# Beta as three bf16 parts for TensorE, and the scan loops of VectorE, ScalarE and GpSimd written out

## The edit

In the early part VectorE writes beta of each group also as three bf16 values that sum to it, and SyncE stores them to HBM. In the scan three loads bring the parts of a batch into a tile KB, and one bf16 product with a constant matrix of ones and zeros over 96 rows spreads and adds them, in place of an f32 product over 128 rows. The copy of beta within HBM is halved. The scan loops of VectorE, ScalarE and GpSimd become straight code with constant waits.

```diff
+                    def split_beta(n, u, value):
...
+                        dve.wait_ge(opb_ready, n + 1 + PRIMED)
+                        dve.wait_ge(parts_stored[u], value)
+                        beta = opb[:, u, :, BO:BO + P]
+                        nc.vector.tensor_copy(parts[:, u, :, 0], beta).then_inc(parts_step, 1)
...
+                        nc.vector.tensor_tensor(beta_in[:], beta, parts[:, u, :, 0], ALU.subtract).then_inc(parts_step, 1)
...
+                        nc.vector.tensor_copy(parts[:, u, :, 1], beta_in[:]).then_inc(parts_step, 1)
...
+                        nc.vector.tensor_tensor(parts[:, u, :, 2], beta_in[:], parts[:, u, :, 1],
+                                                ALU.subtract).then_inc(parts_ready, 1)
...
                         if again:
                             stage_rows(n + XS, u)
                             clear_slot(u)
+                        before = 1 - u % 2
+                        split_beta(n - 1, before,
...
                         dve.wait_ge(ksq_ready, n + 1)
...
+            def store_parts(sp, n, u):
+                sp.wait_ge(parts_ready, n + 2)
+                sp.dma_start(parts_d[ds(n * TG, TG)].rearrange("(j tp) b q f -> (tp b) j (q f)", tp=2),
...
+                    def load_beta_parts(b, v):
+                        for q in range(3):
+                            sp.dma_start(
+                                KB[TG * NB * q:TG * NB * q + TG * NB, v].rearrange("p (s f) -> p s f", f=P),
...
-                        nc.tensor.matmul(BETA, spread_b[X], KV[:, r // TG, r % TG].rearrange("p x f -> p (x f)"),
+                        nc.tensor.matmul(BETA, pick_step[0:PART_ROWS, r % TG], KB[0:PART_ROWS, r // TG, X * UNIT:X * UNIT + UNIT],
                                          start=True, stop=True).then_inc(beta_ps, 1)
...
-                    with pool.Fori(0, BODIES) as i:
+                    for i in range(BODIES):
                         body(i)
...
-                    body(0, True, False)
-                    with act.Fori(1, BODIES - 1) as i:
-                        body(i, False, False)
-                    body(BODIES - 1, False, True)
+                    for i in range(BODIES):
+                        body(i, i == 0, i == BODIES - 1)
...
-                    with dve.Fori(0, BODIES - 1) as i:
-                        body(i, False)
-                    body(BODIES - 1, True)
+                    for i in range(BODIES):
+                        body(i, i == BODIES - 1)
```

More of the change, by code:

```diff
@@ L27 @@
 U32 = mybir.dt.uint32
+BF16 = mybir.dt.bfloat16
 ds = bass.ds
@@ L31 @@
 PRIMED = 1
+PARTS_AHEAD = 16
 def early_fusion_kernel(nc, patches, wtok, idx, embs, wtxt, w_in, w_proj, b_beta, w_out,
-                        gate_w, w_down, w_up, up_b, down_b, iota8, consts, out):
+                        gate_w, w_down, w_up, up_b, down_b, iota8, consts, pick, out):
     IG, _, FK, GT = patches.shape
@@ L66, in early_fusion_kernel @@
     kvb_d = nc.dram_tensor("kvb_dram", [UA, T, SLOTS // 2, 3 * P], F32).ap()
-    beta_d = nc.dram_tensor("beta_dram", [UA, T, SLOTS // 2, P], F32).ap()
+    parts_d = nc.dram_tensor("parts_dram", [T, B, 3, P], BF16).ap()
+    beta_d = nc.dram_tensor("beta_dram", [NB, T, SLOTS // 2, P], F32).ap()
     keyT_d = nc.dram_tensor("keyT_dram", [NB, NB, NS, T, SLOTS], F32).ap()
@@ L91, in early_fusion_kernel @@
             "p2_read_act", "kn_ready", "kqT_read", "tanh_ready", "xt_ps", "xt_read", "sum_ready", "z_ready",
-            "opb_stored0", "opb_stored1", "kqT_stored0", "kqT_stored1", "sq_out0", "sq_out1")}
+            "opb_stored0", "opb_stored1", "parts_stored0", "parts_stored1", "kqT_stored0", "kqT_stored1", "sq_out0", "sq_out1")}
         with nc.Block() as block:
@@ L97, in _ @@
                     sp.sem_inc(s, PRIMED)
+                for u in range(2):
+                    sp.sem_inc(primed[f"parts_stored{u}"], PARTS_AHEAD)
         turns_dve, turns_pool = sem("turns_dve"), sem("turns_pool")
@@ L116, in early_fusion_kernel @@
         scan = whole.enter_context(ExitStack())
-        consts_sb, consts_in = sb(scan, "consts_sb", [P, 5, P]), sem("consts_in")
-        spread_v, spread_b, mask = consts_sb[:, 0, :], [consts_sb[:, 1 + X, :] for X in range(2)], consts_sb[:, 3, :]
-        by_place = consts_sb[:, 4, :]
+        consts_sb, consts_in = sb(scan, "consts_sb", [P, 3, P]), sem("consts_in")
+        spread_v, mask, by_place = (consts_sb[:, k, :] for k in range(3))
         KV = sb(scan, "KV", [P, 2, TG, XM, P])
@@ L127, in key_columns @@
             return held[:, at:at + 31 * KT_COL + 1:KT_COL]
+        parts_stored = [primed[f"parts_stored{u}"] for u in range(2)]
         kv_clear, kt_clear, zero_filled = sem("kv_clear"), sem("kt_clear"), sem("zero_filled")
         ops_in = [sem(f"ops_in{v}") for v in range(2)]
-        OPS_PER_BATCH = 16 * 28
+        OPS_PER_BATCH = 16 * 29
+        PART_ROWS = TG * 3 * NB
         def load_key_columns(sp, b, v):
@@ L152, in load_value_rows @@
                              ).then_inc(ops_in[v], 16)
[L153 to L156, removed]
         with ExitStack() as ctx:
@@ L178, in early_fusion_kernel @@
             beta_in = sb(ctx, "beta_in", [P, NT, P])
+            parts = wtok_sb[:].rearrange("p k d -> p (k d)").bitcast(BF16).rearrange(
+                "p (u j q f) -> p u j q f", u=2, j=NT, q=3)
             ksq = sb(ctx, "ksq", [P, NT, P])
@@ L215, in early_fusion_kernel @@
             compacted = sem("compacted")
+            parts_step, parts_ready = sem("parts_step"), sem("parts_ready")
+            PARTS_STORES = 16
             ksq_ready, kss_ready, beta_in_ready = sem("ksq_ready"), primed["kss_ready"], sem("beta_in_ready")
@@ L235, in store_columns @@
                              qT[:, u].rearrange("p g t s -> p g (t s)")).then_inc(kqT_stored[u], 16)
+            def store_parts(sp, n, u):
+                sp.wait_ge(parts_ready, n + 2)
+                sp.dma_start(parts_d[ds(n * TG, TG)].rearrange("(j tp) b q f -> (tp b) j (q f)", tp=2),
+                             parts[:, u].rearrange("p j q f -> p j (q f)")).then_inc(parts_stored[u], 16)
             def compact(sp, n, u):
                 sp.wait_ge(opb_stored[u], (n - u) * (STORES // 2) + STORES + PRIMED)
-                sp.dma_start(beta_d[:, ds(n * TG, TG)].rearrange("q t s f -> q (t s) f"),
-                             kvb_d[:, ds(n * TG, TG), :, BO:BO + P].rearrange("q t s f -> q (t s) f")).then_inc(
-                                 compacted, 16)
+                sp.dma_start(beta_d[:, ds(n * TG, TG)].rearrange("g t s f -> g (t s) f"),
+                             kvb_d[:, ds(n * TG, TG), :, BO:BO + P].rearrange("(g a) t s f -> a g (t s) f", a=2)[1]
+                             ).then_inc(compacted, 16)
             with nc.Block() as block:
@@ L256, in _, with stores @@
                     sp.dma_start(consts_sb[:], consts).then_inc(consts_in, 16)
-                    store(sp, 0, 0)
-                    store_columns(sp, 0, 0)
-                    with sp.Fori(0, NG // 2 - 1) as i:
+                    def stores(i):
                         for u in range(2):
@@ L263, in _ @@
                             compact(sp, i * 2 + u, u)
+                            store_parts(sp, i * 2 + u, u)
+                    store(sp, 0, 0)
+                    store_columns(sp, 0, 0)
+                    stores(0)
                     sp.wait_ge(zero_filled, 16)
@@ L266, in _ @@
                     load_value_rows(sp, 0, 0)
+                    with sp.Fori(1, NG // 2 - 1) as i:
+                        stores(i)
+                    store_parts(sp, NG - 2, 0)
                     sp.wait_ge(kt_clear, 1)
@@ L359, in text_evacuate @@
                                               ps[0:XK[2][1], 2 + j % 2, 2 * P:3 * P]).then_inc(xcatT_ready, 1)
+                    def split_beta(n, u, value):
+                        dve.wait_ge(patch_h, IG)
+                        dve.wait_ge(opb_ready, n + 1 + PRIMED)
+                        dve.wait_ge(parts_stored[u], value)
+                        beta = opb[:, u, :, BO:BO + P]
+                        nc.vector.tensor_copy(parts[:, u, :, 0], beta).then_inc(parts_step, 1)
+                        dve.wait_ge(parts_step, n * 3 + 5)
+                        nc.vector.tensor_tensor(beta_in[:], beta, parts[:, u, :, 0], ALU.subtract).then_inc(parts_step, 1)
+                        dve.wait_ge(parts_step, n * 3 + 6)
+                        nc.vector.tensor_copy(parts[:, u, :, 1], beta_in[:]).then_inc(parts_step, 1)
+                        dve.wait_ge(parts_step, n * 3 + 7)
+                        nc.vector.tensor_tensor(parts[:, u, :, 2], beta_in[:], parts[:, u, :, 1],
+                                                ALU.subtract).then_inc(parts_ready, 1)
                     def group(n, u, text, again, last):
@@ L377, in group @@
                             clear_slot(u)
+                        before = 1 - u % 2
+                        split_beta(n - 1, before,
```

(40 more changed lines are left out.)

## The computation

```python
beta = sigmoid((xf @ W_beta.T).reshape(T, batch, nb, n) + b_beta)
def step(S, inp):                       # S: batch x 4 blocks x 32 x 32
    logits_t, k_t, v_t, beta_t, q_t = inp
    ...                                 # uw: weights of the top 2 blocks, else 0
    kn = k_t / (norm(k_t) + 1e-06)
    delta = v_t - einsum('bnij,bnj->bni', S, kn)
    S_upd = tanh(beta_t[..., None] * S + delta[..., :, None] * kn[..., None, :])
    S_new = (1.0 - w) * S + w * S_upd
    Sq = einsum('bnij,bj->bni', S_new, q_t)
    ...
```

## The kernel as it stood

| what | value |
|---|---|
| time, median of 3 | 1785.73 us |
| profiled execution: its own time, its span | 1788.02 us, 1786.3 us |
| first and last start of new_state (L953), 288 of them | 398.0 us, 1511.4 us |
| busy in the span: PE, DVE, POOL, ACT | 90%, 77%, 65%, 47% |
| busy in 360 to 1610 us (1250 us): PE, DVE, POOL, ACT | 1157.63, 1096.71, 992.18, 555.53 us |
| granted TensorE clock in that stretch | 0.98 |
| beta spread (L868) in f32, TensorE busy | 296.0 us in 576 passes, 596 ns each |

### Profiler output for the unedited kernel

The page is one execution under the profiler, slowest core; times in us unless marked ns, Lnnn a source line. Parts: engine busy times, 40 slices in busy tenths (PEclk is TensorE's granted clock), DMA queues, the critical chain, the costliest instruction groups (busy, mean ns, idle before and its releaser), DMA issues. The chain is left out here.

```text
span 1786.3 us, 41272 instructions
## 1 busy us (share of the span) xinstructions
PE 1608.3 (90%) x13412; PEld 1073.4 (60%) x13557; DVE 1384.0 (77%) x2188; ACT 836.5 (47%) x1490; POOL 1169.7 (65%) x835
## 2 busy tenths in 40 slices
PE   7999999739999999999999999999999998697774
PEld 5666666426666666666666666666666665465773
DVE  3565655249999999999999999999999997576654
ACT  1555555414444444444444444444444444465666
POOL 6444440027888888888888888888888886662430
PEclk9999999869999999999999999999999998898997
DMA  3232322255545545655555465565546542430008
GB/s 127 60 82 80 87 74 87 77 119 109 88 110 112 97 105 107 120 93 112 115 94 102 101 120 98 110 114 105 104 100 113 97 100 61 129 96 12 1 1 212
DMA packets 176542, 171.14 MB, mean 96 GB/s; under 512 B 61557, under 2 KB 160368, under 8 KB 166788
## 3 DMA queue, kind: packets, MB, share of 16 engines
q1 hardware_dynamic: 168340, 165.77, 42.6%
q0 software_dynamic: 5120, 1.05, 0.7%
q10 hardware_dynamic: 2928, 2.25, 0.6%
HBM read 139.81 MB, written 44.02 MB: 103 GB/s over the span
## 5 line engine op out<-in xcount | busy, mean ns | idle before, releaser
L793 POOL TENSOR_TENSOR keep<-S,route 128x1024 f32<-128x1024 f32 x288 | 566.6, 1967 | 0.0
L790 POOL TENSOR_TENSOR decayed<-S,brep 128x512 f32<-128x512 f32 x288 | 374.7, 1301 | 215.1 <-DVE S L953 188.8
L884 PEld LDWEIGHTS ps<-delta,KV 16*128 16x128 f32 x4608 | 302.0, 185 | 263.3 <-issue 187.9
L818 ACT ACTIVATE ps<-ps 128x512 f32<-128x512 f32 x288 | 167.6, 582 | 577.9 <-PE ps L884 577.9
L884 PE MATMUL ps<-delta,KV 16*128 16x128 f32 x4608 | 411.9, 296 | 24.5 <-ACT ps L814 5.1
L953 DVE TENSOR_TENSOR S<-ps,keep 128x1024 f32<-128x1024 f32 x288 | 352.7, 1225 | 27.4 <-DVE ps L947 1.9
L947 DVE TENSOR_TENSOR ps<-ps,route 128x1024 f32<-128x1024 f32 x288 | 355.0, 1233 | 10.1
L868 PE MATMUL ps<-KV,consts_sb 128*128 128x512 f32 x576 | 296.0, 596 | 9.6 <-DVE zero L977 9.6
L937 DVE TENSOR_TENSOR ps<-ps,S 128x512 f32<-128x512 f32 x288 | 202.4, 703 | 55.7 <-DVE S L953 49.9
L292 POOL DMA_INDIRECT xcat<-emb_dram,rel_g x128 | 127.8, 998 | 122.0 <-DVE xcat L318 82.4
L814 ACT ACTIVATE ps<-decayed 128x512 f32<-128x512 f32 x288 | 173.3, 602 | 66.2 <-POOL decayed L790 31.6
(11 more groups left out here) (175 smaller groups left out, 1674.6 us busy)
## 6 DMA issues: line engine op xcount, KB each, us to landing
brep<-beta_dram SPq DMA_DIRECT2D x280, 256.0 KB, 5.0
kvb_dram<-opb SPq DMA_DIRECT2D x144, 96.0 KB
route<-route_dram SPq DMA_DIRECT2D x72, 128.0 KB, 2.9
out_dram<-held SPq DMA_DIRECT2D x36, 256.0 KB, 3.1
keyT_dram<-kT SPq DMA_DIRECT2D x18, 256.0 KB, 2.4
beta_dram<-kvb_dram SPq DMA_DIRECT2D x18, 256.0 KB
KV<-kvb_dram SPq DMA_DIRECT2D x288, 16.0 KB
KV<-kvb_dram SPq DMA_DIRECT2D x36, 128.0 KB
```

Of the source, the lines that this page charges most:

```text
L790: nc.gpsimd.tensor_tensor(decayed[:, X], S[:, at(1, X)], brep[:, (r // 2) % 2, r % 2, X * UNIT:(X + 1) * UNIT], ALU.mult).then_inc(decayed ...
L793: nc.gpsimd.tensor_tensor(grouped(keep[:, of_half(X)]), grouped(S[:, of_half(X)]), weight(r, 1, X), ALU.mult).then_inc(keep_ready, 1)
L818: nc.scalar.activation(NEW[1][X], ARG[1][X], ACT.Tanh).then_inc(tanh_ready, 1)
L884: mm = nc.tensor.matmul(ARG[a][X][:, u * P:(u + 1) * P], KV[32 * c:32 * c + 16, r // TG, r % TG, 2 * X + m, :], delta[32 * c:32 * c + 16, ...
```

## Forecast, written ahead of the run

VectorE and TensorE were taken to hold the scan's half step at 3.87 us together, with VectorE able to give back little; 17 + 6 + 2 - 3 - 4 = 18 us gained, so 1768 us, between 1746 and 1784.

## On the chip

New time over old: 0.9753, so faster.

The changed kernel takes 1743.30 us (median of 4 runs, 1737.46 to 1744.34), the kernel before 1786.28 us beside it; the ratio is 0.9753, with a 95% interval of 0.9733 to 0.9772. The profiled execution took 1744.34 us with a span of 1742.6 us, against 1788.02 and 1786.3 us.

The account below looks back on a forecast made before the run.

Parts of the forecast that it names:

- That the spread and not the loops carries the gain: Scan: 17 us from TensorE's shorter beta spread, against 6 us from constant waits and 2 us from loop turns.
- The size on TensorE: Scan: f32 spread of 1.02 us replaced, bf16 zeroing takes 0.38; some 0.65 us of each half step come free.
- How far VectorE can follow: Scan: only 0.06 us per half step waits for tanh, 17 us; constant waits add 0.02 us, 6 us.
- The turns of the loops: Scan: nine loop turns cost little, 1113 us against 1111 us for even half steps, so 2 us gained.
- The early part: Early groups: four added VectorE operations, about 2.8 us, fall into an idle stretch of 3.15 us; 3 us charged.
- the loads before the scan: Before the scan: loading constants and parts may cost 4 us.

## Afterwards

### Why the prediction was right in its direction and wrong in its size

The forecast was 1768 us, a gain of 18 us; the kernel gained 43 (1743.30 us, ratio 0.9753). The main cause of the outcome is TensorE's f32 spread of beta. It took 1.02 us of TensorE in each of 288 half steps and now takes 0.38, and the half step fell from 3.87 to 3.69 us, 52 us over the scan. TensorE now has time left: with one more zeroing product in each half step it stayed at 3.69 us.

**That the spread and not the loops carries the gain** was right. With the three loops written out alone the kernel took 1784.83 us against 1785.44; VectorE lost its 0.19 us of idle time before the decay and waited just as long for the retrieved value instead. With beta in bf16 and the loops kept, but VectorE's loop moved by 183 instructions, it took 1742.29 us. The size on TensorE was right too: some 0.65 us of a half step were to come free, the spread fell by 0.64, and the outer products then wait 0.2 to 0.3 us for ScalarE's seed, as forecast.

**How far VectorE can follow** was the step that failed. The prediction took the distances between VectorE's starts for VectorE's own pace: 0.67 us from decay to residual and 0.40 from residual to scaling, with only 0.06 us of waiting for tanh, and 0.02 us more from the constant waits. That made 17 + 6 us. In fact both distances held waits for TensorE, and the trace marks none of them as idle time. The scaling waited for tanh, which waits for TensorE's outer products: in 262 of the 263 half steps between 420 and 1440 us it began 0.03 or 0.04 us after the second tanh ended. The 0.40 us was no half's own pace. In four half steps of five the distance is 0.46 or 0.47 us, in both halves; it is 0.40 where the residual itself began some 0.07 us later. With beta in bf16 and the loops kept, the same 0.19 us of idle time stood before the decay, but the residual came 0.62 us after it and the scaling 0.34 after that. The term was 0.08 us a half step and measured 0.18, that is 52 us instead of 23. The kernel before showed the 0.34 itself: in the first half step of its scan, where tanh (L820) was done as the residual (L941) started, the scaling (L947) came 0.34 us later. In a later half step it came when tanh ended, at 483.72 us. These are lines of the kernel before:

```profile
395.77 0.58 ACT L820 ACTIVATE ps<-ps 128x512 f32<-128x512 f32 x1
...
396.33 0.42 DVE L941 TENSOR_TENSOR delta<-ps,consts_sb 128x256 f32<-128x256 f32 x1 [7.22 <-PE ps L855]
...
396.67 1.22 DVE L947 TENSOR_TENSOR ps<-ps,route 128x1024 f32<-128x1024 f32 x1
...
483.14 0.58 ACT L820 ACTIVATE ps<-ps 128x512 f32<-128x512 f32 x1
...
483.75 1.23 DVE L947 TENSOR_TENSOR ps<-ps,route 128x1024 f32<-128x1024 f32 x1
```

**The turns of the loops**, put at 2 us, cost that little in the kernel before. But the split adds VectorE instructions ahead of the scan, and so moves its loop in the program; the forecast had no term for that. With beta in bf16 and the loops left as they were, VectorE stood 3.1 us at each of seven turns (21.7 us), TensorE's clock fell behind each, and the kernel took 1775.38 us. With 183 empty increments ahead of that loop the waits went and it took 1742.29 us. So writing out VectorE's scan is worth some 32 us here only because it avoids a bad place for the loop; writing out ScalarE's and GpSimd's is worth nothing (1739.19 us with those two as loops). The Trainium skill, "Runtime: NRT & Kernel Launch", section "Instruction fetch mechanics", says that instructions are fetched ahead in sequence and that a taken branch to a target outside the window on chip stops the engine until the target is fetched. The trace agrees: the instruction queue moved 93 packets with the waits and 59 without. That each wait is such a fetch is argued from these packets and not shown by itself; why the loop misses at one place and not at the other was not tried.

**The early part** was right in kind: the split takes 2.17 us (2.8 estimated) and fits into the hole of 3.15 us. With the loads before the scan, 3 + 4 us were charged. The first new_state came 1.5 us later (399.5 against 398.0 us). In the other kernels with beta in bf16 and no increments it came at 399.8 to 401.0 us, and in the kernel with only the loops written out at 395.6 us, so the cost lies between 1.5 and 5.4 us.

**The clock** was missing. In the profiled execution of the changed kernel the granted clock fell to about half in three short stretches of the scan (0.61 from 403 to 410 us, 0.53 from 501 to 508, 0.52 from 735 to 747), which the kernel before did not have between 400 and 1480 us. The scan took 14 us more than 287 even half steps, before 3 us more, so some 11 us of the 52 were given back. The half steps in and just behind the three stretches took 9 of the 14 us. With the loops kept and VectorE's shifted, the clock was 1.00 from 403 to 1460 us and the scan took only 4 us more than even half steps of 3.69 us, although TensorE had the same time to spare. So such stretches come in one execution and not in another, and what brings them is open.

The rest of the sum is 5 us less behind the scan, in unchanged code; it was not explained, and that code took 269.7 to 274.9 us over the eight profiled executions.

### What to carry to other kernels

Where two engines lie on each other, read an engine's own pace at a place where the other can't hold it, such as the first step of a loop, and not from the steady state: waits of 0.05 to 0.1 us show no idle time. Undo each part of a change alone: a part that does nothing by itself (the written-out loops) can be what another part needs. And a change that adds instructions ahead of a loop on an engine can change what each turn of that loop costs; look at the first instruction after each turn.

### What the runs showed of the hardware

A turn of VectorE's loop cost 3.1 us or nothing, with the same body, by its place in the program: 7 waits, 21.7 us, gone when the loop moved by 183 instructions. The packets of the instruction queue went with it, 93 and 59.

With the unshifted loop, a pause of 2.55 us in TensorE's matmuls and one of 0.96 us behind it were followed by a lower granted clock, 0.68 from 647 to 652 us, and the retrieve took 1.10 us instead of 0.69. A fall also came without a pause at a turn: 0.54 and 0.50 in the two slices from 1208 to 1222 us of the same execution.
